# A GNN layer pair on one core: VectorE takes up the next tiles' masks, the fusion and the first tile's results in another order

## The diff under test

In VectorE's list for a turn, `masks(n)` is split into three. The degree sum goes ahead of the layer norm 0 shift, the degree scales behind the first layer norm 1 shift, the integer-to-float mask and the edge rows behind the second one; the other three masks stay where all of them were. The first split of the first aggregate goes ahead of the fourth layer norm 1 shift. All three results of tile 0 are added ahead of the fusion, where two of them came after it. The amount of work is the same.

```diff
--- before.py
+++ after.py
@@ -763,25 +763,29 @@
                 nc.vector.tensor_tensor(hTp[:, :, 1, c], ps(B_HT[c]).rearrange("p (t w) -> p t w", t=TILES),
                                         hTp[:, :, 0, c], ALU.subtract).then_inc(v_hT_lo, 1)
 
-            def masks(t):
+            def count_edges(t):
+                dve.wait_ge(nat_in[t.par], t.dma(2, 2))
+                nc.vector.tensor_reduce(deg[:], adj_n[:, t.par].rearrange("p t k j -> p k t j"), AX.X,
+                                        ALU.add).then_inc(v_adj, 1)
+
+            def edge_mask(t):
+                nc.vector.tensor_copy(mask[:, 0:TILES], adj_n[:, t.par, :, 0]).then_inc(v_adj, 1)
+
+            def score_masks(t):
                 adj_f = mask[:, 0:TILES]
-                dve.wait_ge(nat_in[t.par], t.dma(2, 2))
-                nc.vector.tensor_copy(adj_f, adj_n[:, t.par, :, 0]).then_inc(v_adj, 1)
-                dve.wait_ge(v_adj, t.count(5, 1))
                 nc.vector.tensor_scalar(mask[:, TILES:], adj_f, -1.0, 1.0, ALU.mult, ALU.add).then_inc(v_adj, 1)
                 nc.vector.tensor_scalar(neg[:, 0:TILES], adj_f, -1.0, BIG, ALU.add, ALU.mult).then_inc(v_adj, 1)
                 nc.vector.tensor_scalar(neg[:, TILES:], adj_f, -BIG, None, ALU.mult).then_inc(v_adj, 1)
-                nc.vector.tensor_reduce(deg[:], adj_n[:, t.par].rearrange("p t k j -> p k t j"), AX.X,
-                                        ALU.add).then_inc(v_adj, 1)
 
             def degrees(t):
-                dve.wait_ge(v_adj, t.count(5, 5))
+                dve.wait_ge(v_adj, t.count(5, 1))
                 nc.vector.tensor_scalar(degc[:], deg[:], 1.0, None, ALU.max).then_inc(v_deg, 1)
                 nc.vector.tensor_scalar(noedge[:], deg[:, 0], 0.0, None, ALU.is_equal).then_inc(v_deg, 1)
                 dve.wait_ge(v_deg, t.count(5, 1))
                 nc.vector.reciprocal(rdeg[:], degc[:]).then_inc(v_deg, 1)
 
             def edge_rows(t):
+                dve.wait_ge(v_adj, t.count(5, 2))
                 dve.wait_ge(v_deg, t.count(5, 3))
                 nc.vector.tensor_tensor(edges[:], mask[:, 0:TILES],
                                         noedge[:].unsqueeze(2).broadcast_to([P, TILES, N]),
@@ -820,6 +824,7 @@
 
             def shift_scores(t):
 
+                dve.wait_ge(v_adj, t.count(5, 5))
                 dve.wait_ge(s_sc, t.count(1, 1))
                 nc.vector.tensor_tensor(a[:].rearrange("p (m t) j -> p m t j", m=2),
                                         sc[:].unsqueeze(1).broadcast_to([P, 2, TILES, N]),
@@ -986,13 +991,20 @@
                     down_scales()
                     mean_scales(t)
                     low_weight("WadjT", w1s[:, 0], 2, (s_W1_hi, 1), v_W1_lo)
+                if more:
+                    count_edges(n)
                 if more2:
                     norm0_shift(m)
                 residual0(t, 0)
                 norm1_shift(t, 0)
+                if more:
+                    degrees(n)
                 residual0(t, 1)
                 split_h2(t, 0)
                 norm1_shift(t, 1)
+                if more:
+                    edge_mask(n)
+                    edge_rows(n)
                 residual0(t, 2)
                 split_h2(t, 1)
                 norm1_shift(t, 2)
@@ -1000,29 +1012,26 @@
                     low_weight("WrevT", w1s[:, 1], 3, (s_W1_hi, 2), v_W1_lo)
                 residual0(t, 3)
                 split_h2(t, 2)
+                split_agg(t, 0, 0)
                 norm1_shift(t, 3)
-                for q in range(4):
+                for q in range(1, 4):
                     split_agg(t, 0, q)
                 split_h2(t, 3)
                 if start:
                     rank_rows()
                     low_weight("WselfT", w1s[:, 2], 4, (s_W1_hi, 3), v_W1_lo)
                 if more:
-                    masks(n)
-                    degrees(n)
+                    score_masks(n)
                     shift_scores(n)
                 for q in range(4):
                     split_agg(t, 1, q)
                 if more:
-                    edge_rows(n)
                     mean_scales(n)
                     weights(n)
                     off_edge_weights(n)
-                result_self(t, 0)
+                result(t, 0)
                 if more:
                     fusion(n)
-                result_adj(t, 0)
-                result_rev(t, 0)
                 result(t, 1)
                 result(t, 2)
                 if more:
```

## The program it belongs to

```python
h = relu(layernorm(x))
# layer 0
att = (h @ W1.T + b1) @ (h @ W2.T + b2).T / 28.0            # per graph
dia = softmax(where(adj == 0, NEG, att))
prior = softmax(where(adj == 0, NEG, 2.0 * adj + 4.0 * adj))
fus = softmax(where(adj == 0, NEG, dia * prior))            # "fusion"
g1 = (fus @ h) @ W3.T + b3
no_self = softmax(where(adj == 1, NEG, att))
x = x + g1 + (no_self @ g1) @ W4.T + b4
# layer 1
h = relu(layernorm(x))
deg, rdeg = adj.sum(-1), adj.T.sum(-1)                      # at least 1
ctx = (adj @ (h @ Wadj.T + badj)) / deg + (adj.T @ (h @ Wrev.T + brev)) / rdeg + h @ Wself.T + bself
out = x + ctx + rel(adj, deg, rdeg)                         # a low-rank term of adj and the degrees
```

## Baseline

| what | value |
|---|---|
| time, median of 3 runs | 771.91 us (770.95 to 772.44) |
| profiled execution: its own time / its span | 772.14 us / 770.3 us |
| TensorE busy | 738.8 us (96%), weight loads 455.4 us (59%) |
| VectorE busy | 608.3 us (79%) |
| ScalarE busy | 370.3 us (48%) |
| GpSimd busy | 238.0 us (31%) |
| chain that ended last | PE 63%, DVE 29%, issue 4%, ACT 3%, POOL 1% |
| VectorE, one turn's instructions that the change moves | |
| mask cast L769 / degree sum L774 | 0.29 / 0.68 us |
| degree scales L779, L780, L782 | 0.17 + 0.16 + 0.20 us, partly overlapped: 0.41 us in the chain |
| edge row L786 | 0.42 us |
| fusion L859, L861, L863, L866 (two halves) | 0.41 + 0.42 + 0.18 + 0.84 us |
| a result step, each of L885, L892, L899 | 0.62 us |

### Its profile

The page is one execution under the profiler, slowest core; times in us unless marked ns, Lnnn a source line. Parts: engine busy times, 40 slices in busy tenths (PEclk is TensorE's granted clock), DMA queues, the critical chain, the costliest instruction groups (busy, mean ns, idle before and its releaser), DMA issues.

```text
span 770.3 us, 16121 instructions
## 1 busy us (share of the span) xinstructions
PE 738.8 (96%) x6461; PEld 455.4 (59%) x6461; DVE 608.3 (79%) x1521; ACT 370.3 (48%) x651; POOL 238.0 (31%) x269
## 2 busy tenths in 40 slices
PE   8989899999999999999999999999999999999878
PEld 6555556666665666666566666656666665566545
DVE  6798879787787978878797887879788787958654
ACT  5766273553727355362735536273553627335230
POOL 2341524224152422315242231524223152421210
PEclk9899999999999999999999999999999999999989
DMA  9613414244351514434152443414234441503121
GB/s 317 189 43 76 129 38 109 63 88 120 76 125 28 123 63 87 121 77 123 37 113 66 83 123 73 124 39 111 68 83 125 76 120 36 112 30 43 42 42 42
DMA packets 123804, 68.95 MB, mean 90 GB/s; under 512 B 99408, under 2 KB 120400, under 8 KB 123728
## 3 DMA queue, kind: packets, MB, share of 16 engines
q1 hardware_dynamic: 123728, 67.91, 36.2%
HBM read 30.93 MB, written 12.58 MB: 56 GB/s over the span
## 4 chain that ended last, share of the span: by engine, by line
PE 63%; DVE 29%; issue 4%; ACT 3%; POOL 1%; POOLq 0%; DVEq 0%
PE bank L1105 50%; PE bank L1202 4%; DVE yz_lo L910 4%; PE bank L1179 4%; PE bank L1217 2%; DVE An L851 1%; DVE rdeg_h L792 1%; DVE a L828 1%; DVE amax L830 1%; DVE a L832 1%; DVE x L899 1%; ACT h2n L607 1%; DVE x L885 1%; DVE esum L838 1%; DVE deg L774 1%
## 5 line engine op out<-in xcount | busy, mean ns | idle before, releaser
L482 POOL TENSOR_TENSOR rstd<-ve,minus_half 128x1 f32<-128x1 f32 (+1 forms) x80 | 63.6, 795 | 302.2 <-DVE ve L808 163.9
L1179 PE MATMUL bank<-WselfT_hi,h2Tp 128*128 128x384 f16 x384 | 101.9, 327 | 0.0
L493 POOL TENSOR_TENSOR hn<-h,hn 128x384 f16<-128x384 f32 x60 | 56.2, 967 | 110.6 <-DVE a L832 110.6
L1105 PE MATMUL bank<-hTp,G_hi 128*128 128x512 f16 x288 | 87.8, 387 | 1.1 <-DVE hTp L763 1.1
L502 POOL TENSOR_TENSOR x<-xin,bias 128x384 f32<-128x384 f32 x64 | 61.9, 999 | 84.1 <-DVE Fn L866 69.7
L1105 PE MATMUL bank<-WrevT_hi,yz_hi 128*128 128x384 f16 x192 | 63.4, 330 | 12.2 <-DVE x L899 12.0
L676 ACT ACTIVATE yz_hi<-bank 128x256 f16<-128x256 f32 (+1 forms) x128 | 51.9, 487 | 47.5 <-PE bank L1217 47.5
L653 ACT ACTIVATE yz_hi<-bank 128x512 f16<-128x512 f32 x96 | 48.8, 612 | 49.1 <-PE bank L1202 49.1
L1105 PE MATMUL bank<-WadjT_hi,yz_hi 128*128 128x384 f16 x192 | 63.5, 331 | 7.4 <-DVE yz_lo L910 7.2
L904 DVE SCALAR_TENSOR_TENSOR yz_lo<-bank,yz_hi 128x512 f16<-128x512 f32 x96 | 59.0, 683 | 11.9 <-ACT yz_hi L653 11.7
L607 ACT ACTIVATE h2n<-x,nmr,rstd 128x384 f16<-128x384 f32 x64 | 45.1, 704 | 47.2 <-DVE nmr L813 46.0
(11 more groups left out here) (179 smaller groups left out, 1651.0 us busy)
## 6 DMA issues: line engine op xcount, KB each, us to landing
xin<-in_x SPq DMA_DIRECT2D x16, 768.0 KB, 4.7
out<-x SPq DMA_DIRECT2D x64, 192.0 KB, 1.9
adj_l<-in_adj_lay SPq DMA_DIRECT2D x32, 256.0 KB, 4.0
adj_n<-in_adj_nat SPq DMA_DIRECT2D x32, 128.0 KB, 2.4
w1s<-in_w SPq DMA_DIRECT2D x3, 576.0 KB, 11.7
x<-in_w SPq DMA_DIRECT2D x3, 384.0 KB, 5.1
h2n<-in_w SPq DMA_DIRECT2D x1, 576.0 KB, 7.3
yz_lo<-in_w SPq DMA_DIRECT2D x1, 576.0 KB, 8.2
```

The source lines that it names most:

```text
L482: nc.gpsimd.tensor_tensor(rstd[:, ln, part], ve[:, ln, part], minus_half[:, part], ALU.pow).then_inc(signal, 1)
L493: nc.gpsimd.tensor_tensor(hn[:, t.par, i, 1], h0[:, i], hn[:, t.par, i, 0], ALU.subtract).then_inc(g_h_lo, 1)
L1105: last = nc.tensor.matmul(to, lhsT, rhs, start=(k == 0), stop=(k == len(products) - 1))
L1179: last = nc.tensor.matmul(ps(B_SELF[i], D), lhsT, rhs, start=False, stop=(k == len(g) - 1))
```

## Expected

TensorE, busy 96% of the span, was taken to bound the kernel. 14 x 0.86 = 12.0 us, less 0.6, gives 11.4 us off 771.9: 760.5 us predicted, range 757.5 to 764.5.

## On the chip

The edit saved 2.4% of the run time.

The changed kernel takes 753.5 us (752.43 to 754.13, 4 runs) against 771.6 us: a ratio of 0.9761, interval 0.9749 to 0.9774. That is 18.1 us less, where 11.4 were forecast, and outside the range of 757.5 to 764.5.

What follows compares the result with a forecast made beforehand.

Steps and rivals of the forecast that it cites:

- its one repeating wait: TensorE waiting for a tile's third result, at the end of a VectorE chain: 12.0 us in 14 times.
- 14 x 0.86 us: TensorE's wait for the first tile's last result, 0.86 us in each of 14 turns, goes: 12.0 us saved.
- The allowance: 0.04 us a turn for the second split before the third residual, and for the first turn: 0.6 us taken off.
- the tight place: Before the third residual, mask and edge row take 0.65 us where 0.22 are idle; 0.3 us of slack stays.
- The claim that the result comes 3.1 us earlier: VectorE's chain to the first tile's last result loses 3.4 us, 0.3 comes back; TensorE's 0.86 us wait goes altogether.
- The 0.3 us said to come back from ScalarE's copies: ScalarE's copies of the second aggregate end only at 347.09 and VectorE needs them, so an estimated 0.3 us returns.
- The claim that the fusion ends no later: VectorE's fusion stands behind two more results, about 1.23 us, but starts about 1.3 earlier, so ends no later.
- The moved work in the layer norm gaps: The moved VectorE work meets idle time in the layer norm stretch; the second split moves from 336.25 to about 336.7.
- The strongest way to the other side: Late second split or moved aggregate split stalls TensorE, for instance 1.0 us in each of 14 turns: 774 us; slower 0.04.

## Afterwards

### Why the prediction was wrong in size

The main cause of the 18.1 us: in each turn TensorE stood still for 1.02 us ahead of the rev product of tile 2, until VectorE had added the first tile's last result, and for 0.18 us ahead of the adj product of tile 1, until VectorE had split the second aggregate. Both stalls are gone. Taken apart, the results put ahead of the fusion remove the 1.02 us and leave the 0.18, and the moved masks, degrees and edge rows alone remove both. A turn fell from 44.98 to 43.76 us, and 13 middle turns alone make 15.9 us.

- **What bounds the kernel, and what would be relieved.** It was said that TensorE is the bound and that its one repeating wait, for the first tile's result in a reused bank, ends a long VectorE chain. The direction and the place were right, but it was not the only repeating wait, as the third point shows. The wait's row, 12.0 us in 14 times, is gone; TensorE's share of the chain that ended last went from 63% to 90%, and VectorE's from 29% to 7%.
- **The term that was mis-sized: 14 x 0.86 us.** This was the step that failed. The idle time shown was taken for the loss of a turn, 0.86 us where it was 1.20: 1.02 in this place and 0.18 in another (next point). A matmul's record lasts 0.33 us while the next one follows after 0.163, so the first 0.16 us of each stall lies under a record. Measured in four kernels, stall and idle time shown were 1.02 and 0.85, 0.61 and 0.45, 0.94 and 0.78, 0.18 and nothing: 0.16 to 0.18 us missing each time. The loss in this place was 1.02 us, 0.16 x 14 = 2.2 us more than forecast, and 0.31 us in the one turn whose stall no row listed.
- **The wait that was missed altogether.** The 0.18 us ahead of tile 1's adj product stood in no list of waits. It was to be seen only in the start times, 0.35 us between two matmuls that otherwise follow after 0.163. With the results put first and the masks left where they were, it stayed, and the turn took 43.94 us; with the masks moved as well it went, and the turn took 43.76. About 0.18 x 14 = 2.5 us. The forecast of 11.4 us with 2.2, 0.3 and 2.5 added is 16.4.
- **The allowance.** 0.6 us was taken off for the first turn and the tight place. Neither cost it. In the profiled executions the first turn became 1.45 us shorter (49.84 to 48.39 us): 1.02 us are its stall ahead of the rev product, and 0.43 us go with the clock, which was granted at 0.79 from 40 to 48 us before and at 1.00 after. With these 0.6 us the sum is 17.0 of the 18.1 us.
- **The claim that the result comes 3.1 us earlier against a wait of 0.86, so that it goes altogether.** It held: from the start of the turn the first tile's last result ended 3.0 us earlier. After the change it ended at 343.43 us and TensorE used it at 345.25, 1.8 us of slack. The parts are a little off. Mask, degree sum, scales and edge row were put at 1.6 us by their durations, which add up to 1.8; by start times 1.57 came off. The 0.3 us said to come back from ScalarE's copies came from elsewhere: VectorE showed no idle time before the splits, but three result steps in a row take 0.72 us each from start to start, not 0.62. The two halves of the change overlap: results ahead of the fusion alone gave 756.7 us, the moved masks alone 754.2, both 753.5. What counts is the stall, not the sum of what is cut.
- **The claim that the fusion ends no later.** In the turn it ended 0.07 us later (35.83 us after the turn's start against 35.76). This cost nothing: its transposes start 37.32 us after it.
- **The linear step behind it.** The degree sum alone, 0.62 us out of the chain, shortened a turn by 0.60 us (761.8 us). Here a turn gave back what the chain lost while a stall was left, and nothing beyond.
- **The moved work in the layer norm gaps.** It was said to be free but for one tight place, where the second split would keep 0.3 us of slack. In a middle turn the split ended at 326.84 us and TensorE began the aggregates at 327.20, 0.36 us of slack, and no wait was shown; the first matmul of the aggregates starts 0.26 us after its forerunner, as before.
- **The strongest way to the other side,** a stall of TensorE behind the late second split or behind the aggregate split put ahead of the fourth shift, came true once, for the second split: a wait of 0.8 us ahead of the aggregates in the first turn, where a weight split stands in the same stretch. It did not repeat. It was absent when only the results were put first, and there with the masks alone. It cost nothing: with and without it TensorE came to the adj product of tile 1 34.4 us after the start of that turn, as the split of the second aggregate bound it there.

The Trainium skill, page "Perfetto Trace Analysis", section "Tensor Engine Instruction (MATMUL, LD_WEIGHTS)", says that a matmul's recorded end is estimated from the instruction's size, not observed; the records of 0.33 us at a pace of 0.163 agree. Its section "Identifying the Most-Contended Engine" says that the share of matmul busy time is a poor measure of how close a kernel is to its limit, and names MFU (the FLOPs done as a share of the peak) and the share of weight loads instead. Here the first went from 96% to 97% while the time fell by 2.4%; the second went from 59% to 61%, at an unchanged 455 us.

### What to carry to other kernels

Measure a stall of TensorE from start to start of its matmuls, less the distance at which they normally follow; the idle time shown is less by the overlap of two records, here 0.16 us, and short stalls are not listed at all (here those of 0.18 and 0.31 us). Where two cuts shorten the same chain, compare each with the stall and not their sum: the first one that covers it takes the gain, and the second only buys slack, unless it stands ahead of another wait. Look for the gaps in one turn, then multiply by the turns.

### What the runs showed of the hardware

VectorE operations with both inputs in SBUF took longer while GpSimd worked, and this was part of the stall. In the changed kernel with two more VectorE operations ahead of the splits, these two (128x512 f32, mask + neg) are alike. In the tile's statistics their median is 686 ns, but the longest took 1405 (ns min/median/max, first and last start us):

```profile
L1028 DVE TENSOR_TENSOR extra<-mask,neg x30: 682/686/1405, 75.5 to 703.3; 128x512 f32<-128x512 f32 x30
```

GpSimd's subtractions begin beside them, released by the score step just ahead, and took 4.36 us for four instead of the 3.53 of the changed kernel without the two operations. Its timeline, without and then with them:

```profile
336.39 3.53 POOL L493 TENSOR_TENSOR hn<-h,hn 128x384 f16<-128x384 f32 x4 [6.53 <-DVE a L837]
```

```profile
345.19 4.36 POOL L494 TENSOR_TENSOR hn<-h,hn 128x384 f16<-128x384 f32 x4 [6.52 <-DVE a L838]
```

Turn 14 has none of these subtractions, as no turn follows the next one. There the two operations took 1.29 us together, in each of the other 14 turns 2.00. VectorE's timeline in a middle turn and in turn 14:

```profile
345.03 2.00 DVE L1028 TENSOR_TENSOR extra<-mask,neg 128x512 f32<-128x512 f32 x2
...
702.68 1.29 DVE L1028 TENSOR_TENSOR extra<-mask,neg 128x512 f32<-128x512 f32 x2
```

The kernel before shows the same on a tiny step of its chain with 8 elements a partition, both inputs in SBUF, again in a middle turn and in turn 14:

```profile
349.34 0.88 DVE L792 SCALAR_TENSOR_TENSOR rdeg_h<-rdeg,down 128x8 f32<-128x8 f32 x1
...
709.19 0.16 DVE L792 SCALAR_TENSOR_TENSOR rdeg_h<-rdeg,down 128x8 f32<-128x8 f32 x1
```

From 344 to 350 us GpSimd was busy for 2.69 of 6 us, from 702 to 708 for none, at a granted clock of 1.00 and nearly the same DMA share (0.38 and 0.36). Up to this step the two turns run alike; it starts 30.19 us after the turn's start in both. The step was 0.72 us shorter there, and the stall ahead of the rev product was 0.31 us instead of 1.02, less by 0.71. So some 0.7 us of that stall came from a step that took 0.16 us when GpSimd was idle. Moving that step or GpSimd's subtractions was not tried.

By the Trainium skill, page "SBUF — State Buffer", section "Who interferes with whom", a VectorE instruction with two SBUF inputs contends with a GpSimd instruction that reads SBUF. The times agree, in turns with the GpSimd work and without it; no run took the GpSimd work away by an edit, so other work that turn 14 lacks is not excluded.
